# A two-layer kernel of Mamba, GRU, experts, LSTM, RWKV and tree: loops written out, one input projection split, three products joined

## What was changed

Every `Fori` loop (over the four sequences and over slots 1 to 15, on all engines) becomes a Python loop, so the program holds each turn as code of its own and its waits are on constants. B's input projection is in two parts: the four column blocks of the gates f and o, which show as sixteen matmul instructions, stay behind the experts, and the two of g, eight instructions, come in the next slot between A's first step and B's first step. In Mamba, the columns of `W_in` are reordered to z, x, C, B, dt; the product for B and dt by tokens is one of 72 columns instead of two of 64 and 8, and the one for B and C by features is one with 128 rows instead of two with 64.

```diff
-OFF_X, OFF_B, OFF_C, OFF_DT = DI, 2 * DI, 2 * DI + NS, 2 * DI + 2 * NS
+OFF_X, OFF_C, OFF_B, OFF_DT = DI, 2 * DI, 2 * DI + NS, 2 * DI + 2 * NS
...
-            with pe.Fori(1, B + 1) as it:
+            for it in range(1, B + 1):
...
                 for c in range(UN):
                     for k in range(KD):
                         tk = uT[:, k, c * P:(c + 1) * P]
-                        mm_(bdt[:, c, 0:NS], tk, win[:, k, OFF_B:OFF_B + NS], start=k == 0, stop=k == KD - 1)
-                    for k in range(KD):
-                        tk = uT[:, k, c * P:(c + 1) * P]
-                        last = mm_(bdt[:, c, NS:], tk, win[:, k, OFF_DT:], start=k == 0, stop=k == KD - 1)
+                        last = mm_(bdt[:, c], tk, win[:, k, OFF_B:], start=k == 0, stop=k == KD - 1)
                 last.then_inc(p_bdt, 1)
-                for bank, off in ((4, OFF_B), (5, OFF_C)):
-                    for k in range(KD):
-                        last = mm_(ps[0:NS, bank], win[:, k, off:off + NS], uT[:, k], start=k == 0, stop=k == KD - 1)
+                for k in range(KD):
+                    last = mm_(ps[:, 4], win[:, k, OFF_C:OFF_C + 2 * NS], uT[:, k], start=k == 0, stop=k == KD - 1)
                 last.then_inc(p_bc, 1)
...
-            def inputs_b(c):
-                wait(pe, M_x2, c + 1)
-                project(XGB, wBx, ((0, 0), (1, 1), (2, 4), (3, 5)), c, B_xg)
-                project(XCB, wBx, ((0, 2), (1, 3)), c, B_xc)
+            def inputs_b(c, half):
+                if half == 0:
+                    wait(pe, M_x2, c + 1)
+                    project(XGB, wBx, ((0, 0), (1, 1), (2, 4), (3, 5)), c, B_xg)
+                else:
+                    project(XCB, wBx, ((0, 2), (1, 3)), c, B_xc)
...
-                inputs_b(c)
+                inputs_b(c, 0)
...
                     if a:
                         step(i, s, wA3, COLS_A, topA, YA, A_x, (A_h, A_rest, A_lo), A_pre)
+                    if b and s == 0:
+                        inputs_b(i - 1, 1)
                     if b:
                         step(i - 1, s, wB3, COLS_B, topB, YB, B_x, (B_h, B_rest, B_lo), B_pre)
...
-            with pe.Fori(1, NSLOT) as i:
+            for i in range(1, NSLOT):
                 slot(i)
...
-                nc.scalar.copy(BT, ps[0:NS, 4]).then_inc(a_bc, 1)
-                nc.scalar.mul(CT, ps[0:NS, 5], NS ** -0.5).then_inc(a_bc, 1)
+                nc.scalar.copy(BT, ps[NS:, 4]).then_inc(a_bc, 1)
+                nc.scalar.mul(CT, ps[0:NS, 4], NS ** -0.5).then_inc(a_bc, 1)
```

More of the change, by code:

```diff
@@ L445, in _ @@
             slot(0, b=False)
-            with pool.Fori(1, NSLOT) as i:
+            for i in range(1, NSLOT):
                 slot(i)
@@ L912, in _ @@
             x_sigmoids(1, 0)
-            with act.Fori(1, B + 1) as it:
+            for it in range(1, B + 1):
                 def z_sigmoids(g):
@@ L1023, in _ @@
             slot(0, b=False)
-            with act.Fori(1, NSLOT) as i:
+            for i in range(1, NSLOT):
                 slot(i)
@@ L1140, in _ @@
             silu_x(1, 0)
-            with dve.Fori(1, B + 1) as it:
+            for it in range(1, B + 1):
                 taps(it, 1)
@@ L1507, in _ @@
             slot(0, b=False)
-            with dve.Fori(1, NSLOT) as i:
+            for i in range(1, NSLOT):
                 slot(i)
@@ L1725, in col @@
         return np.ascontiguousarray(a.reshape(-1, P).T)
+    order = np.r_[0:2 * DI, 2 * DI + NS:2 * DI + 2 * NS, 2 * DI:2 * DI + NS, 2 * DI + 2 * NS:DPROJ]
     arrays = {
@@ L1729 @@
         "W1T": turned(f["L0_cond_W1"]), "W2T": turned(f["L0_cond_W2"]), "b1": col(f["L0_cond_b1"]),
-        "b2": col(f["L0_cond_b2"]), "WinT": turned(f["L0_attn_W_in"]),
+        "b2": col(f["L0_cond_b2"]), "WinT": np.ascontiguousarray(f["L0_attn_W_in"].T[:, order]),
         "conv": np.ascontiguousarray(f["L0_attn_conv_w"].reshape(KI, P, TAPS).transpose(1, 0, 2)),
```

## The computation

```python
x = x + mamba(haar_gate(x, cond), W_in, conv_w, A_log, dt_bias, W_out)   # L0_attn
x = x + moe_ffn(gated_recurrence_A(x, cond, ...), ...)                   # L0_cond2, L0_ffn
x = x + rwkv(recurrence_B(x, cond, Wk, Wr), ...)                         # L1_cond, L1_attn
x = x + tree_ffn(modulated(x, cond, weight), W_in, b_in, W_out)          # L1_cond2, L1_ffn

# mamba: proj = x @ W_in.T, cut into z, x_conv, B, C and dt
z, x_conv = proj[..., :512], proj[..., 512:1024]
Bm, Cm, dt_raw = proj[..., 1024:1088], proj[..., 1088:1152], proj[..., 1152:]

def step_A(h, x_t):                      # 512 steps, batch 4, width 256
    hidden, output = split(sigmoid(concat([x_t, h]) @ w_W + w_b))
    memory = x_t @ wx_W + wx_b + hidden * (h @ wh_W + wh_b)
    return output * h + (1 - output) * tanh(memory)

def step_B(c, h, x_t):                   # 512 steps, on x after the experts
    f, o, g = split(x_t @ Wk + h @ Wr)
    c = c * sigmoid(f) + (1 - sigmoid(f)) * tanh(g)
    return c, sigmoid(o) * tanh(c)

# moe_ffn: one shared and seven routed experts, 256 -> 704 -> 256, top 2 of 7
```

## Where the time went without the edit

| | before |
|---|---|
| median of 3 runs | 3087.88 us (3081.53 to 3089.69) |
| the profiled execution | 3079.18 us, its span 3076.2 us |
| instructions | 128040 |
| TensorE (PE) matmuls, busy | 2831.1 us, 92% |
| VectorE (DVE) busy | 1885.5 us, 61% |
| ScalarE (ACT) busy | 1130.2 us, 37% |
| instruction queues | 404 packets of 6.62 MB and 271 of 2.22 MB |
| TensorE clock granted, recurrent steps (1041.37 to 1114.00 us) | 0.52 |
| TensorE clock granted, experts (1114.00 to 1185.70 us) | 0.96 |

### Profiler output for the unedited kernel

How to read it: one execution, slowest core, us unless ns; L and a number is a source line. 1 busy time by engine, 2 the same in 40 slices (tenths; PEclk the granted TensorE clock), 3 DMA queues, 4 the chain that set the end, 5 groups by cost and what they waited for, 6 DMA issues and landing times.

```text
span 3076.2 us, 128040 instructions
## 1 busy us (share of the span) xinstructions
PE 2831.1 (92%) x48252; PEld 2494.4 (81%) x48252; DVE 1885.5 (61%) x10192; ACT 1130.2 (37%) x5347; POOL 371.1 (12%) x1215
## 2 busy tenths in 40 slices
PE   6899599999999999999999999999999999639999
PEld 4555499999999999999899999999999999624444
DVE  5767638384756566565747383847565665566663
ACT  2333216152534344342525162525343343223331
POOL 3000001010101111111101010101011111042200
PEclk8988695959686777768685959586867777659999
DMA  2000700000000000000000000000000000100000
GB/s 98 0 0 0 227 1 5 3 5 3 4 3 4 4 3 4 3 5 2 5 2 6 3 5 2 5 3 4 4 4 4 3 4 3 61 14 0 7 7 14
DMA packets 26204, 41.26 MB, mean 13 GB/s; under 512 B 8129, under 2 KB 18617, under 8 KB 25273
## 3 DMA queue, kind: packets, MB, share of 16 engines
q1 hardware_dynamic: 25529, 32.42, 3.2%
HBM read 30.32 MB, written 2.10 MB: 11 GB/s over the span
## 4 chain that ended last, share of the span: by engine, by line
PE 86%; DVE 7%; issue 4%; ACT 2%; POOL 1%; DMA 0%; DVEq 0%; SPq 0%; POOLq 0%; ACTq 0%
PE ps L683 35%; PE ps L742 22%; PE ps L754 10%; PE ps L840 4%; PE ps L857 3%; PE ps L653 3%; PE ps L808 2%; PE ps L636 1%; PE ps L527 1%; PE ps L554 1%; DVE arena L1168 1%; PE ps L715 1%; PE ps L609 1%; PE ps L566 1%; DVE arena L1606 1%
## 5 line engine op out<-in xcount | busy, mean ns | idle before, releaser
L683 PE MATMUL ps<-hfB,wB 128*128 128x4 bf16 (+2 forms) x18432 | 601.1, 170 | 61.9 <-DVE hfB L1353 33.6
L683 PE MATMUL ps<-hfA,wA 128*128 128x4 bf16 (+2 forms) x18432 | 590.5, 170 | 65.6 <-DVE hfA L1292 35.4
L683 PEld LDWEIGHTS ps<-hfA,wA 128*128 128x128 bf16 x18432 | 541.6, 104 | 99.3 <-DVE hfA L1292 28.9
L683 PEld LDWEIGHTS ps<-hfB,wB 128*128 128x128 bf16 x18432 | 551.1, 105 | 85.6 <-DVE hfB L1353 27.8
L1413 DVE TENSOR_TENSOR sgM<-sgM,ps 128x256 f32<-128x256 f32 x352 | 148.4, 421 | 591.6 <-ACT sgM L985 591.2
L742 PE MATMUL ps<-hA,arena 128*128 128x128 f32 x3392 | 469.2, 289 | 0.0
L742 PEld LDWEIGHTS ps<-hA,arena 128*128 128x128 f32 x3392 | 439.3, 205 | 0.0
L985 ACT ACTIVATE sgM<-ps 128x256 f32<-128x256 f32 x352 | 135.3, 384 | 794.9 <-PE ps L742 794.9
L754 PE MATMUL ps<-hE,arena 128*128 128x128 f32 x2816 | 372.2, 275 | 0.0
L754 PEld LDWEIGHTS ps<-hE,arena 128*128 128x128 f32 x2816 | 342.7, 192 | 0.0
L1251 DVE TENSOR_REDUCE smB<-ps 128x8 f32<-128x32 f32 x1536 | 288.7, 188 | 50.6 <-PE ps L683 38.4
(11 more groups left out here) (254 smaller groups left out, 3608.6 us busy)
## 6 DMA issues: line engine op xcount, KB each, us to landing
arena<-in_rg SPq DMA_DIRECT2D x7, 640.0 KB, 7.3
arena<-in_ru SPq DMA_DIRECT2D x7, 640.0 KB, 7.6
arena<-in_rd SPq DMA_DIRECT2D x7, 640.0 KB, 8.1
arena<-in_xT SPq DMA_DIRECT2D x2, 1024.0 KB, 7.1
outT<-arena SPq DMA_DIRECT2D x8, 256.0 KB, 2.6
arena<-in_fWinT SPq DMA_DIRECT2D x1, 2040.0 KB
arena<-in_WinT SPq DMA_DIRECT2D x1, 1160.0 KB, 9.6
arena<-in_fWoutT SPq DMA_DIRECT2D x1, 1024.0 KB
```

What stands on the lines that cost most here:

```text
L683: last = mm_(y[:, m - lo, q, 0:parts], w3[:, part, k, cols[m] * P:(cols[m] + 1) * P], h3[:, 0:parts, k], start=part == 2 and m == lo and k ...
```

## Forecast, written ahead of the run

At the slot edges TensorE was taken as the limit, with waits there from the jump back; 33 us from 15 edges and 2 us from Mamba make 35 us off 3087.88, giving 3053 us, range 3036 to 3068.

## Timing with the edit

Run time went down by 0.77%.

The changed kernel takes 3060.71 us (median of 4 runs, 3059.29 to 3062.67) against 3084.7 us of the kernel before (4 runs, 3078.74 to 3089.69): ratio 0.9923, interval 0.9902 to 0.9945, 24 us less. Its profiled execution took 3060.85 us with a span of 3059.1 us. One correction to the description of the change: of B's gate columns those of f and g stay behind the experts, and those of o are the two blocks that move.

The account below looks back on a forecast made before the run.

Parts of the forecast that it names:

- this cause: At the slot edges, TensorE's unexplained waits were read as refill of the instruction stream after the jump back: 50.1 us.
- The prediction's count: TensorE's waits at the slot edges: 31, twice for each of 15 turns and once more, 50.1 us in all.
- 2.2 us net: Slot edge: B's first step ends near 1042.9 instead of 1045.13, for each of 15 slots, 33 us in all.
- wait 1.3 us: Slot edge: with the split, TensorE waits some 1.3 us for input copies before B's first step at about 1041.8.
- the 0.44 us: Slot edge: time until VectorE starts its copies of B's inputs after ScalarE's copy (0.37), taken as 0.44 us.
- a little more: Slot edge: straight code in the old order, without the split, would have saved a little more; no size given.
- the 35 forecast: Whole kernel: 35 us off 3087.88, from 33 us at the slot edges and 2 us in Mamba.
- 3.6 us off TensorE: Mamba layer: the joined products take some 3.6 us of TensorE's time off each sequence.
- 2 us in all: Mamba layer: 0.5 us gained for each of four sequences, since what follows hangs on VectorE's taps and then ScalarE.

## Looking back

### Why the prediction was right, and where its terms were off

The main cause: TensorE stood still at each of the 14 jumps back of the slot loop, twice at each, 49.3 us in 28 waits, and written out it has 2.0 us in 5 short waits for no visible cause. With the loops written out and nothing else the kernel took 3044.57 us against 3082.73 beside it, 38.2 us less, more than the 24 us of the whole change. The prediction named this cause, and that run shows it. The trace of before shows the jump itself: TensorE's branch instruction takes 3.32 to 4.04 us at each of the 14. The prediction's count, two waits for each of 15 turns and one more, was off: a loop of 15 turns jumps back 14 times, and the other three of its 31 waits are short ones (0.23 to 0.28 us) inside slots.

The Trainium skill ("Runtime: NRT & Kernel Launch", "Instruction fetch mechanics") says that instructions are prefetched in sequence only, in blocks of 16 KiB, and that a taken branch out of the blocks held forces a fetch before execution goes on. The traces agree: the long waits stand behind the jump and nowhere else, a packet of 16.4 KB of the instruction queue ends 1.2 to 1.9 us before the end of each, and in the loop of the Mamba layer, 576 TensorE instructions long against 5922, no packet arrives behind the first turn and the branch takes 0.21 to 0.25 us.

Point by point:

- The edge of a slot, from the start of B's projection to A's second step, was to shorten by 2.2 us net in each of 15 turns, 33 us. It fell from a mean of 8.25 to 5.98 us, 34 us. The sum is right in part by luck: the 14 edges with a jump gave 2.5 us each, more than forecast, and the edge at the entry of the loop, which has no jump, grew by 1.0 us.
- The change moves the last third of B's projection behind A's first step, and B's first step was to wait 1.3 us for the copies of its inputs after it. It waited 0.93 us, 15.2 us in 16 waits. The mechanism is right. The term that was too large is the 0.44 us taken from the kernel before for the time between ScalarE's copy and VectorE's: there it was 0.44 to 0.67 us at the 14 jumps and 0.14 at the entry of the loop, and in straight code it is 0.09 in every slot, so it was itself a cost of the loop.
- Straight code with B's projection whole was said to save "a little more". That was too small a word: put back in one part, the kernel took 3043.80 us against 3060.71, 16.9 us less, and a second pair without the joined products differs by 13.7 us. A's first step alone had covered both copies: B's first step then started 1.09 us after A's, against 2.97 us with the second part between them.
- A term was missing. The prediction took the recurrent steps between the edges to cost what they had. In straight code the 32 steps of a slot took 70.92 us instead of 70.36, 8.4 us in all, and 70.87 to 70.92 in every kernel with the loops written out and its waits left as they were. VectorE's instruction for B's new state waits for ScalarE and for GpSimd. In the loop a register instruction well ahead of it carried the wait for GpSimd; in straight code an extra semaphore instruction right ahead of it waits for ScalarE, and the write starts 0.102 us after ScalarE's end instead of 0.033. With the wait for GpSimd moved to an earlier instruction the extra one is gone, the write starts after 0.033 us again and the steps took 70.21 us; the same move in the loop kernel changed nothing (70.36 to 70.39). With the next point this is 12.3 of the 18 us that lie between the 35 forecast and the 17.1 by which the two profiled spans differ.
- The experts were also taken as unchanged. They took 0.26 us more in each slot, 3.9 us in all, and 66.36 to 66.55 us in the straight kernels against 66.17 and 66.36 in the two loop kernels. The traces show that it is the granted clock: over the 120 such stretches of the eight profiles the length follows the mean clock alone (correlation above 0.999), from 65.5 us at 0.972 to 67.1 at 0.948, with 0.962 in the mean before and 0.957 with the change. What moved the clock stays open.
- Mamba's joined products were to take 3.6 us off TensorE in each sequence and bring 2 us in all. The first part is right: the products took 7.21 us of each sequence before and 3.67 after. TensorE then waited 2.51 us for VectorE ahead of the next product, where it had not waited before. The profile showed the layer 3.7 us later (315.62 to 319.35). Kernels with the same code there ended it at 311.84 and at 323.82, with a granted clock of 0.90 to 0.95 in one and 0.86 in the other, so neither number is the change's. By the times the joining does between 0.8 us of good and 2.5 us of harm: nothing that can be told from zero.

In sum: 34.1 us won at the edges, less 8.4 in the steps, 3.9 in the experts, 3.4 ahead of the first slot's router and about 1 outside these stretches, is the 17.1 us between the two profiled spans (3076.2 and 3059.1); the medians lie 24 us apart, and single runs of the kernel before spread over 11 us. The forecast of 35 us was counted off the 3087.88 us of the kernel before's first three runs.

### What to carry to other kernels

When an engine waits at each turn of a hardware loop for nothing that the trace shows, count the waits: two for each jump back and none at the entry of the loop or in the turns that are written out points to the jump, and one build with the loops written out tells. Look at the length of the body too: here each jump of a loop of 576 TensorE instructions cost some 0.2 us, and each of a loop of 5922 cost 3.5. Don't split a product to fill a gap until you have asked what follows it: here a step of 1.05 us already covered the copies, and moving the last third of the product behind that step uncovered them in each slot. After writing loops out, look again at instructions with two waits at the end of a dependence chain, and hang the one that is always long satisfied on an earlier instruction of the same engine: the 32 steps of a slot gained 0.7 us by it, though the times alone do not resolve the gain.

### What the runs showed of the hardware that was not expected

- A jump back of the long loop cost TensorE two waits, not one: in one slot 1.89 us right behind it, then 1.63 us after 44 matmuls (36 of A, 8 of B) and their weight loads, the same 44 at all 14 jumps. The next 16 KB packet of the instruction queue came only after the first wait (1041.86 to 1042.82 us, A's step from 1041.37).
- At a jump back of the short loop of the Mamba layer the branch took 0.21 to 0.25 us, and no instruction packet came.
- A second wait on a VectorE instruction that was satisfied at least 1.39 us before still cost: 0.07 us on each of 400 instructions (139.0 against 110.1 us of idle time). The Trainium skill ("Perfetto Trace Analysis", "Identifying Dependency Chains") says that an instruction which waits on several engines may have semaphore instructions inserted ahead of it. The traces agree: in straight code one stands ahead of each of the 512 writes of B's state, 0.036 us behind ScalarE's end, and the write starts 0.066 us after it.
- The same code at the same work took 67 or 72 us for a sequence in the Mamba layer, as the granted clock was 0.95 or 0.86. The Trainium skill ("TensorE: Matmul & The Clock Gate", Part 1) says that the number of matmuls that run at the lower clock varies from run to run. The two profiles, of kernels with the same code in this layer, fit that, and do not show what set the clock.
